# Four graph layers with a state-space part: stages B to D reordered, four mask places, and the state-space chunk joints rearranged

**Profiler page.** The page is one execution under the profiler, slowest core; times in us unless marked ns, Lnnn a source line. Parts: engine busy times, 40 slices in busy tenths (PEclk is TensorE's granted clock), DMA queues, the critical chain, the costliest instruction groups (busy, mean ns, idle before and its releaser), DMA issues. The chain is left out here.

```text
span 1613.4 us, 27792 instructions
## 1 busy us (share of the span) xinstructions
PE 1267.9 (79%) x8498; PEld 893.1 (55%) x8498; DVE 1252.6 (78%) x2435; ACT 609.7 (38%) x965; POOL 409.1 (25%) x202
## 2 busy tenths in 40 slices
PE   6289998898888898878887986738887876987554
PEld 4278787787777777767675665513243333333122
DVE  3888878876778888857665455669989989998995
ACT  3744444443111111112221354426724753662332
POOL 0000000000000000010000000067856775785782
PEclk8699999999899999989998999879999998999898
DMA  5379888885676676556656465477867875786792
GB/s 201 110 278 334 302 301 315 313 316 206 238 258 247 245 259 247 213 180 213 212 198 202 141 205 163 157 240 256 285 216 245 274 270 197 258 274 224 259 296 72
DMA packets 97370, 379.94 MB, mean 235 GB/s; under 512 B 12186, under 2 KB 21154, under 8 KB 89122
## 3 DMA queue, kind: packets, MB, share of 16 engines
q1 hardware_dynamic: 93156, 377.24, 67.5%
q10 hardware_dynamic: 4160, 2.10, 0.4%
HBM read 343.09 MB, written 36.21 MB: 235 GB/s over the span
## 5 line engine op out<-in xcount | busy, mean ns | idle before, releaser
L526 POOL TENSOR_TENSOR s2T<-feat,adjt 128x1024 f32<-128x1024 f32 x128 | 381.3, 2980 | 156.5 <-DVE state L559 117.2
L399 PE MATMUL PS<-mT,idf 128*128 128x512 f32 x512 | 254.2, 630 | 125.9 <-DVE mT L562 125.9
L568 DVE TENSOR_TENSOR_SCAN y<-PS,state,s2T 128x1024 f32<-128x1024 f32 x128 | 299.2, 2340 | 28.0 <-POOL s2T L526 15.4
L1103 PE MATMUL PS<-y,mT 128*128 128x256 f16 x2048 | 247.4, 282 | 46.2 <-DMA mT<-scratch_mT 44.1
L1103 PEld LDWEIGHTS PS<-y,mT 128*128 128x128 fp8e4 x2048 | 204.2, 101 | 84.7 <-issue 54.8
L399 PEld LDWEIGHTS PS<-mT,idf 128*128 128x128 f32 x512 | 93.8, 196 | 281.7 <-DVE mT L562 196.3
L476 ACT ACTIVATE PS<-y2b,Aneg 128x1024 f32 (+1 forms) x128 | 141.7, 1115 | 185.9 <-DVE y L568 180.8
L562 DVE TENSOR_TENSOR mT<-y,adjt 128x1024 f32<-128x1024 f32 x128 | 174.2, 1362 | 17.0 <-PE PS L399 17.0
L1040 PE MATMUL PS<-y,s1T 128*128 128x262 f16 x1024 | 135.4, 280 | 52.3 <-DVEq L1393 25.6
L1127 POOL TENSOR_TENSOR xs<-xn,b1row 128x128 f32 (+1 forms) x32 | 14.5, 453 | 632.7 <-issue 389.5
L1457 DVE SCALAR_TENSOR_TENSOR adjt<-adjt 128x1024 f32<-128x1024 f32 (+1 forms) x96 | 151.4, 1577 | 11.4 <-DVE xn L1466 6.3
(11 more groups left out here) (207 smaller groups left out, 1462.0 us busy)
## 6 DMA issues: line engine op xcount, KB each, us to landing
adjt<-scratch_bc SPq DMA_DIRECT2D x256, 512.0 KB, 4.6
adjt<-in_adj_dram SPq DMA_DIRECT2D x32, 2048.0 KB, 8.5
mT<-scratch_mT SPq DMA_DIRECT2D x96, 512.0 KB, 5.0
adjt<-in_adj_dram SPq DMA_DIRECT2D x32, 1024.0 KB, 5.2
adjt<-in_adj_dram SPq DMA_DIRECT2D x64, 512.0 KB, 4.2
scratch_mT<-mT SPq DMA_DIRECT2D x32, 512.0 KB, 7.8
scratch_s1T<-s1T SPq DMA_DIRECT2D x32, 512.0 KB, 6.7
s1T<-scratch_s1T SPq DMA_DIRECT2D x32, 512.0 KB, 6.0
```

Source lines behind the costliest of these rows:

```text
L399: ins = p.matmul(PS[:, sums_at(h) + b, :], idf[:], hC[i % NHC][:, b * BANK:(b + 1) * BANK], start=False, stop=(n == DS - 1))
L526: g.tensor_tensor(dBu[:, i % 2, :], half(dtu4, a, h), BC[:, i % NB, 0, :], ALU.mult).then_inc(S["m_dBu"], 1)
L568: v.tensor_tensor_scan(hh[:, i % 4, :], decay(i), dBu[:, i % 2, :], state[:, i:i + 1], ALU.mult, ALU.add).then_inc(S["m_h"], 1)
L1103: ins = p.matmul(PS[:, par, 0:2 * D], mT[:, par, j * P:(j + 1) * P], y[:, j, 0:2 * D], start=(j == 0), stop=(j == NT - 1))
```

**Timings so far.**

- time, median of 3 runs: 1616.5 us (1608.73 to 1619.6)
- the profiled execution: 1615.28 us, its span 1613.4 us
- mean granted PE clock: 0.94
- PE busy: 1267.9 us (79%)
- DVE busy: 1252.6 us (78%)
- ACT busy: 609.7 us (38%)
- POOL busy: 409.1 us (25%)
- DMA: 379.94 MB, 235 GB/s

**Reference program.**

```python
x = layernorm(x + L0(x, h0, a, temp, adj))     # attention: U = softmax(mask(leaky_relu(f1 + f2.T)))
x = layernorm(x + L1(x, adj, W1, b1))          # graph convolution: d * ((adj + I) @ (d * (x @ W1))) + b1
x = layernorm(x + L2(x, adj, Wg, bg, ...))     # relu(adj @ x @ Wg + bg), layer norm, then the state-space part
x = layernorm(x + L3(x, adj, W3, B3))          # weights only where adj < 1 and the sensitivity is not zero
```

**Patch.**

**Stage B, arithmetic.** L0's output is regrouped. A column `rsum = k2*(-c3) + c1` is made once. POOL makes `xs = xs + feat*k2` in four blocks of eight tiles (`own`: two 128x1024 operations each; the first before tile 0, the others at steps 1 to 3), scales `h0` and adds it to `xs` for each tile (two 128x128 operations, signal `b_q`). DVE's tail keeps three operations ahead of the norm, where it had six. In `lowpart` DVE no longer keeps the projection in `feat`; it adds it, scaled with `dinv = deg*dsc`, into `xs`, and waits for POOL's bias sum (`b_cp`).

**Stage B, order.** PE's projection goes from two tiles back to three and to a place between the two groups of 32 matmuls; ACT's evacuation of it moves ahead of the tile's own. The `h0` load waits for `b_q` and no longer for the norm. PE starts tile 0 with 28 of 32 matmuls before the last rows of `feat` are split.

**Stages C and D.** Masks get four places (`masks4`: both of `mT`, both of `s1T`); SP asks for the mask of tile t before the check row of tile t-2. `opening` lets PE do 28 of the 32 matmuls of tiles 0 and 1 of the next stage before the lag steps of the running one. PSUM banks are released after the tail's first operation (`c_tail`, `d_tail`), not after the norm. C's tail loses one DVE operation; ACT applies the factor to its half. Loops of PE and SP run over four tiles.

**State-space part.** Six rows of the first chunk are asked for at tile 26 of D, where they don't lie on D's check rows (which move to column 3072). The row loop is shifted by four steps. The sequence of requests and what each waits for stay the same; the scratch write of the next chunk, still after index 23, therefore comes four steps later. The time-step sums go in four parts (steps 26, 27, 29, 30) in place of two (26, 28), the first `dtu` multiply moves to step 29 and the second behind the gate. The projection out goes in two parts, behind steps 0 and 1 of the next chunk. The norms move one step later.

```diff
+        PLACE = {"b": 0, "c": 0, "d": 3 * N // 4}
+        masks4 = [m[:, k, :] for m in (mT, s1T) for k in range(2)]
+        NM = len(masks4)
+        HEAD = NT - 4
...
-        PE_AHEAD = {8: range(8), ... 20: [23], 26: [24], 28: [25]}
-        ACT_AHEAD = {11: [0], ... 26: [11, 12], 29: [13], 31: [14]}
-        DVE_AHEAD = {28: [0]}
+        PE_AHEAD = {8: range(8), ... 20: [23], 26: [24], 27: [25], 29: [26], 30: [27]}
+        ACT_AHEAD = {11: [0], ... 26: [11, 12], 30: [13]}
+        DVE_AHEAD = {29: [0]}
...
-        SYNC_D = {18: [0]}
+        SYNC_D = {18: [0], 26: [1]}
...
+            if part == 1:
+                q.wait_ge(S["m_bcS"], CR["m_bcS"] + 16)
+                q.wait_ge(S["c_chk"], NT)
+                for k, i in ((0, 0), (0, 1), (1, 0), (0, 2), (0, 3), (1, 2)):
+                    row(k, i, 0, 0)
+                return
             def chunk(c, a, more):
-                row(0, 0)
                 for i in range(PER):
-                    if i + 1 < PER:
-                        row(0, i + 1)
-                    row(1, i)
+                    for k, j in ((0, i + NB + 1), (1, i + NB)):
+                        if j < PER:
+                            row(k, j, c, a)
+                        elif more:
+                            if (k, j) == (0, PER):
+                                q.wait_ge(S["m_bcS"], c * 16 + (CR["m_bcS"] + 32))
+                            row(k, j - PER, c + 1, a + 1)
                     if more and i == SYNC_AHEAD:
                         ahead(0, c + 1, a + 1)
...
+                if more:
+                    early({0: lambda: project(0, TPC // 2), 1: lambda: project(TPC // 2, TPC)})
...
-                    early({6: root, 7: scaled})
+                    early({1: lambda: ahead(14, c + 1, a + 1), 7: lambda: (root(), scaled())})
...
-                    early({0: lambda: ahead(1, c + 1, a + 1), 1: lambda: gated(c, a, NH - 1), 4: norms, 6: roots})
+                    early({1: lambda: (gated(c, a, NH - 1), ahead(1, c + 1, a + 1)), 5: norms, 6: roots})
...
+            def opening(st, prev, y):
+                def products():
+                    p.wait_ge(S[prev + "_low"], HEAD)
+                    for it in range(2):
+                        p.wait_ge(S[f"{st}_ldM{it}"], 16)
+                        p.wait_ge(S[prev + "_tail"], NT - 1 if prev == "b" else NT - 1 + it)
+                        for j in range(HEAD):
+                            p.matmul(PS[:, it, 0:2 * D], masks4[it][:, j * P:(j + 1) * P], y[:, j, 0:2 * D], start=(j == 0), stop=False)
+                return products
...
+            def own(k):
+                r = slice(k * NT // 4, (k + 1) * NT // 4)
+                g.tensor_tensor(feat[:, r, :], feat[:, r, :], k2[:, r].unsqueeze(2).broadcast_to([P, NT // 4, D]), ALU.mult).then_inc(S["b_own"], 1)
+                g.wait_ge(S["b_own"], 2 * k + 1)
+                g.tensor_tensor(xs[:, r, :], xs[:, r, :], feat[:, r, :], ALU.add).then_inc(S["b_own"], 1)
...
+                    g.tensor_scalar(h0t[:, par, :], h0t[:, par, :], sc[:, 26:27], None, ALU.mult).then_inc(S["b_hs"], 1)
+                    g.wait_ge(S["b_own"], 2 if static is not None and static < 4 else 8)
+                    g.wait_ge(S["b_hs"], it + 1)
+                    g.tensor_tensor(tile(xs, it), tile(xs, it), h0t[:, par, :], ALU.add).then_inc(S["b_q"], 1)
...
-                ct(v.scalar_tensor_tensor(out=tb[:, D:2 * D], in0=tb[:, 0:D], scalar=sc[:, 27:28], in1=row(feat, t), op0=ALU.mult, op1=ALU.add))
-                ct(v.scalar_tensor_tensor(out=tb[:, 0:D], in0=tb[:, 0:D], scalar=coe[:, 1:2], in1=row(xs, t), op0=ALU.mult, op1=ALU.add))
-                ct(v.scalar_tensor_tensor(out=tb[:, 0:D], in0=tb[:, D:2 * D], scalar=one(k2), in1=tb[:, 0:D], op0=ALU.mult, op1=ALU.add))
-                v.wait_ge(S[f"b_h{par}"], (t - par) * 8 + 16)
-                ct(v.scalar_tensor_tensor(out=tb[:, 0:D], in0=h0t[:, par, :], scalar=sc[:, 26:27], in1=tb[:, 0:D], op0=ALU.mult, op1=ALU.add))
+                v.wait_ge(S["b_q"], t + 1)
+                ct(v.scalar_tensor_tensor(out=tb[:, 0:D], in0=tb[:, 0:D], scalar=one(rsum), in1=row(xs, t), op0=ALU.mult, op1=ALU.add))
...
-                    ct(v.tensor_tensor(tb[:, 0:D], ta[:, par, 0:D], row(feat, it), ALU.add))
-                    ct(v.tensor_tensor(tb[:, 0:D], PS[:, par, 0:D], tb[:, 0:D], ALU.add))
-                    ct(v.scalar_tensor_tensor(out=tb[:, 0:D], in0=tb[:, 0:D], scalar=deg[:, bass.ds(it, 1)], in1=row(xs, it), op0=ALU.mult, op1=ALU.add))
+                    ct(v.scalar_tensor_tensor(out=tb[:, 0:D], in0=PS[:, par, 0:D], scalar=deg[:, bass.ds(it, 1)], in1=ta[:, par, 0:D], op0=ALU.mult, op1=ALU.add))
+                    v.sem_inc(S["c_tail"], 1)
+                    ct(v.tensor_tensor(tb[:, 0:D], tb[:, 0:D], row(xs, it), ALU.add))
```

More of the change, by code:

```diff
@@ L324, in mamba_sync @@
                 ahead(0, c0, 0)
-            q.wait_ge(S["d_chk"], NT)
+                q.wait_ge(S["m_bcS"], c0 * 16 + (CR["m_bcS"] + 16))
+                for i in range(NB):
+                    row(0, i, c0, 0)
+                    row(1, i, c0, 0)
+            else:
+                q.wait_ge(S["d_chk"], NT)
+                row(1, 1, 0, 0)
+                row(1, 3, 0, 0)
+            row(0, NB, c0, 0)
             with q.Fori(0, NCH - 1) as a:
@@ L400, in steps, with project @@
                     ins.then_inc(S["m_y"], 1)
+                    if i in hooks:
+                        hooks[i]()
             def tail(c, a, more, early):
[L402 to L409, removed]
+                def project(lo, hi):
+                    if lo == 0:
+                        p.wait_ge(S["m_dtu"], c * NH + (2 * NH if more else NH))
+                        p.wait_ge(S["m_yg"], c * NH + (CR["m_yg"] + NH))
+                        passed(p)
+                    for t in range(lo, hi):
+                        for h in range(NH):
+                            ins = p.matmul(PS[:, FRONT + t // 4, t % 4 * D:t % 4 * D + D], yg[:, h, t * P:(t + 1) * P], wout[:, h, :], start=(h == 0), stop=(h == NH - 1))
+                    if hi == TPC:
+                        ins.then_inc(S["m_yo"], 1)
+                if more:
+                    early({0: lambda: project(0, TPC // 2), 1: lambda: project(TPC // 2, TPC)})
+                else:
+                    project(0, TPC)
             if part is not None:
                 return ahead(part, 0, 0)
-            chunks(p, ahead, 26, steps, tail, c0)
+            chunks(p, ahead, 24 + NH * TB, steps, tail, c0)
         def mamba_scalar(s, ch, c0, part=None):
@@ L865, in build, with tiles @@
         block = ctx.enter_context(nc.Block())
-        def tiles(eng, step, n=NT, lag=0, at={}):
-            start = 4 if lag else 2
+        def tiles(eng, step, n=NT, lag=0, at={}, per=2, ended=None):
+            start = 4 if lag or per > 2 else 2
             for it in range(start):
-                step(it, it % 2, it)
+                step(it, it % per, it)
             for stop in [*sorted(at), n]:
-                with eng.Fori(start // 2, stop // 2) as i:
-                    step(i * 2, 0, None)
-                    step(i * 2 + 1, 1, None)
+                full = start + (stop - start) // per * per if start % per == 0 else start
+                if full > start:
+                    with eng.Fori(0, (full - start) // per) as i:
+                        for k in range(per):
+                            step(i * per + (start + k), (start + k) % per, None)
+                for it in range(full, stop):
+                    step(it, it % per, it)
                 if stop in at:
@@ L879, in tiles @@
                 start = stop
+            if ended is not None:
+                ended()
             for it in range(n, n + lag):
-                step(it, it % 2, it)
+                step(it, it % per, it)
         @block.sync
```

182 lines of the change are left out of this document (102 added, 80 removed).

**Effect.** Run time went down by 4.1%.

The changed kernel takes **1547.9 us** (median of four runs, 1543.2 to 1551.7) beside 1613.5 for the kernel before (1608.7 to 1619.6): a ratio of 0.959, 95% interval 0.954 to 0.964. The profiled execution took 1551.7 with a span of 1549.9, so 63.5 less span than before.

| stretch | forecast | measured |
|---|---|---|
| A | 0 | -3.3 |
| B with POOL's new work, from A's last product to B's | -21 | -25.9 |
| B to C | -6 | -5.5 (18.9 to 13.4) |
| C, 30 tiles | -21 | -15.3 (145.8 to 130.5) |
| C to D | -4.5 | -4.4 (15.8 to 11.4) |

The account below looks back on a forecast made before the run. The prediction took DVE to set B, mask waits with DVE close behind in C, mask and ACT waits in D, DVE in the state-space part. Terms summed to -87.5: 1615.3 to 1527.8, or 1529 on the median's scale; range 1502 to 1568.

Parts of the forecast that it names:

- first rival: Stage B: POOL takes back what DVE gave up, B ends at +17 in place of -21, time 1567; chance 0.12.
- B, body and POOL's work: Stage B: PE leads at 7.65 us a tile, 30 tiles give -27; POOL's new large operations cost +6.
- fourth rival: Stage B: loads land too late, making the kernel slower than before, about 1620 or above; chance 0.03.
- Hand-overs: Between stages: early matmuls shorten B to C from 18.9 to 12.8 (-6) and C to D from 15.8 to 11.3 (-4.5).
- C: Stage C body: DVE's cycle falls from 4.54 to about 4.15, masks no longer hold PE; 30 tiles give -21.
- D: Stage D: at most the 18.2 us of mask waits go, ACT's 12.3 stays; -14 (0 to -25).
- The +4 for the rows: Stage D: six rows prefetched at tile 26 fill the queue ahead of two check rows, costing +4.
- second rival: D and joints give nothing: 0 in place of -14, +10 in place of -8, time 1561; chance 0.15.
- D to the scan: Between D and first scan: POOL starts once its reduction is over, 1047.1 against 1060.44; -13 (-9 to -13.3).
- State-space joints: Three chunk joints: two waits go (-5.9 each), the late scratch write costs +3.3 to +4 each; together -8 (-18 to +10).
- The 4.25: Each joint: DVE's 4.25 us wait for PE's projection out goes, as DVE has a PE step between its halves.
- The 1.63: Each joint: the 1.63 us wait for time-step sums goes, as the sums come in four parts.

Follow-up runs that it names:

- experiment 1: Changed kernel with the next chunk's B and C written to scratch four steps earlier, behind step 19 as before the change: 1531.0 us.
- experiment 7: Changed kernel with an extra ACT square root behind each state-space block in D: 1546.1 us; then, with D's check cut to 32 columns: 1537.3 us.
- experiment 3: Changed kernel with the first state-space rows requested only behind D's last check, as before the change: 1552.1 us.
- experiment 8: Changed kernel plus the early write of experiment 1, with the projection out in one part: 1544.7 us, against 1531.0.
- experiment 9: Changed kernel with early write, POOL's B operations cut by tile, reduction behind the state-space part and POOL held until DVE finishes D: 1527.5 us.
- experiment 6: Changed kernel without POOL's eight large B operations: 1539.2 us; with them cut into 64: 1549.5. The pair is DVE's first combination and check in B.

**Why the prediction came out where it did.**

Forecast 1529, measured 1547.9: inside the range of 1502 to 1568, 19 above the sum, whose terms missed both ways. On the scale of the profiled execution it is 24, of which some 6 are the long joints of that execution (experiment 1). As a gain it is 87.5 forecast and 65.7 measured, since the kernel before now took 1613.5. B came out 4.9 better than its term and hid as much of the misses in C, D and the way to the scan; that much is luck. The ends of the terms, added as squares without the first rival's end of B, give about 1510 to 1558 and not 1504 to 1554.

- **B, body and POOL's work.** PE leads, as said; tiles of 7.5 in place of 7.65, and POOL's lock measured 7.2 where I put 6. The loads land in time; the fourth rival never showed. How much of the gain is the shorter list of DVE and how much the new order of PE and ACT was not separated.
- **Hand-overs** of products: about half a microsecond off or less.
- **C.** The step that failed is its DVE cycle: 4.54 less one operation and "a dependent gap" was put at 4.15, but the gaps stay, and DVE's cycle is 4.28 and the steady tile 4.29 (-15.3 for -21). That the masks count here was right; that they count for all of it I did not see.
- **D.** "At most the 18.2 of mask waits go" was taken nearly whole: they went, and 17.5 of waits came in their place (13.6 - 1.7 for DVE, 17.9 - 12.3 for ACT). What D gained, 6.2, lies mostly elsewhere: PE is busy for 145.4 where it was 147.5, and the rest is in short gaps. I had named ACT alone as what is late next; it is DVE (experiment 7). The +4 for the rows was 0 (experiment 3). The second rival (D and the joints give nothing) came about halfway true.
- **D to the scan.** The failed step is "POOL can start once its reduction is over, 1047.1". I took the end of the 0.39 us row for the end of POOL's work. POOL then stands 6.9 us, with two MODIFY_POOL_CONFIG at the start of them, and that was hidden in the 13.3 of the earlier trace rows. Half of the term was never to be had by earlier rows.
- **State-space joints.** The 4.25 went (experiment 8). The 1.63 goes in every joint with the early write; with the late one the sums are late in 11 of 30 joints, and in all three of the changed kernel's profile. The late write was named, and its first effect put right at +3.3 to +4; mis-sized is its total, 4 to 5 a joint and up to 7 with what follows from it. Without it, the part takes 16.6 less than before, 5.5 a joint: the 5.9 that the prediction put on the two waits was a fair sum, but for the write.

**What to carry to other kernels.**

When a step of a queue is counted in loop turns, and the loop now asks ahead, move the counts of everything else in that queue by as much; here one number held 17 us. When a wait is to go, look for the list that is nearly as long: D's masks hid DVE, C's hid a DVE list that costs 0.18 us a tile more than what comes next. And of a wait that has two causes, removing one gives only what lies above the other; before the whole is booked as a gain, look in the rows for time that nothing is named for.

**What the runs showed of the hardware.**

- POOL stands idle for 6 to 8 us on going from a reduction to a multiply or back: 6.86 behind the reduction in the changed kernel (6.8 to 7.8 in nine of the runs above), 5.91 ahead of it when it stands at the end (experiment 9), in timelines that name no releaser. In each of these gaps the trace has two MODIFY_POOL_CONFIG on the next operation's line; in experiment 9:

```profile
L1212 POOLq MODIFY_POOL_CONFIG  x2: 4/4/4, 1497.7 to 1497.7; - x2
```

  The reduction follows at 1503.39, 5.7 us later. The Trainium skill (GPSIMD Engine Reference, "2.1 Instruction dispatch") states that a first call to freshly loaded code costs some 6 us with no instruction to be seen, counted from such a MODIFY_POOL_CONFIG. The 6.9 and 5.7 us here agree; no run took the load alone away.
- A POOL and a DVE operation can each be the one that waits: a small POOL scaling in B's opening takes 3.71 us beside the pair of experiment 6 and, in the steady tiles, 0.60:

```profile
413.35 3.71 POOL L1197 TENSOR_SCALAR tails<-tails,sc 128x128 f32<-128x128 f32 x1
...
455.92 0.60 POOL L1197 TENSOR_SCALAR tails<-tails,sc 128x128 f32<-128x128 f32 x1 [5.57 <-DMA tails<-in_L_gnn_h_dram]
```

- With the late write, a joint's step 30 starts 4.65 or 6.3 to 6.4 us behind step 29, and both occur in one execution (the first joint long and the others short in seven of the runs). What picks one was not tried.
